# Attention of 16 small heads: masked fp32 keys in four row groups, probabilities as stationary operand, one output product

## The edit

The queries and keys are kept in fp32. The queries stay as projected; of the keys four copies are kept, and copy t holds only the 8 features of head t in each group of 32 (the others are multiplied by zero). A scores product then contracts 32 rows, of which 8 count. Query-major, one product of 512 columns makes the four heads of a row group; key-major there are 16 products as before. The output product has a head's probabilities as stationary operand and its 8 value columns with a ones column as the 9 moving ones; a reciprocal and one multiplication on VectorE then give token-major heads for each sequence. At the end the heads are transposed, copied and projected once with the compacted output weights `WXO`. The selection matrices and value windows go. The diff, cut to its core:

```diff
-        WX = sb("WX", [P, 5, P])
+        WX = sb("WX", [P, 3, P])
+        WXO = sb("WXO", [P, P])
...
-        DUP = sb("DUP", [P, 4 * GROUPS, P], F32R)
+        PLACE = sb("PLACE", [P, 4])
...
-        qs = per_stream("qs", [P, GROUPS, N], F32R)
-        ks = per_stream("ks", [P, GROUPS, N], F32R)
-
-        vz = per_stream("vz", [P, GROUPS * DIAG])
+        qn = per_stream("qn", [P, N])
+        km = per_stream("km", [P, 4, N])
+
+        va = per_stream("va", [P, ROWS, HEADS, WIDE])
+        ht = per_stream("ht", [P, ROWS, P])
+        rden = per_stream("rden", [P, HEADS])
...
-                act.dma_start(WX[:, :, :], wx).then_inc(setup["wx"], 16)
+                act.dma_start(WX[:, :, :], wx[:, 0:3, :]).then_inc(setup["wx"], 16)
+                for g in range(4):
+                    act.dma_start(WXO[SPAN * (2 * (g % 2) + g // 2):SPAN * (2 * (g % 2) + g // 2 + 1), :],
+                                  wx[2 * SPAN * (g % 2):2 * SPAN * (g % 2) + SPAN, 3 + g // 2, :]).then_inc(
+                        setup["wx"], 16)
...
+                nc.vector.tensor_reduce(PLACE[:, :], IDENT.rearrange("p (a t d) -> p t a d", t=4, d=HEAD), AX.XY,
+                                        ALU.add)
...
+                    nc.gpsimd.memset(va[s][:, :, :, :], 1.0)
...
-                    for s in both:
-                        for tile in inv[s]:
-
-                            nc.gpsimd.memset(tile, 0.0)
-                    for b in range(ROWS):
-                        for s in both:
-                            pool.wait_ge(sig["v_kept"][s], 1)
-                            if b:
-
-                                pool.wait_ge(sig["pv"][s], b)
-                            nc.gpsimd.tensor_copy(windows(s, 0), vals[s][:, b, :].rearrange(
-                                "p (t g d) -> p t g d", g=4, d=HEAD)).then_inc(
-                                sig["windows"][s], 1)
...
-                    def scores(s, rows_of, cols_of, toks):
-                        for t in range(GROUPS):
-                            for g in range(4):
-                                part = slice(32 * g, 32 * g + 32)
-                                last = nc.tensor.matmul(ps[s][:, g, t * P:(t + 1) * P], rows_of[s][part, t, toks],
-                                                        cols_of[s][part, t, toks], start=False, stop=t == GROUPS - 1,
-                                                        skip_group_check=True)
-                        return last
...
-                    for which in range(2):
-                        for s in both:
-
-                            pe.wait_ge(sig["high"][s], which + 1)
-                            pe.wait_ge(sig["low"][s], which + 1)
-                            if which == 0:
-
-                                pe.wait_ge(sig["v_kept"][s], 1)
-                                pe.wait_ge(sig["k_kept"][s], 1)
-                            for t in range(GROUPS):
-                                if which == 1:
-
-                                    pe.wait_ge(sig["dup_out2" if t % 2 else "dup_out"][s], t // 2 + 1)
-                                at = 2 * GROUPS * which + t
-                                nc.tensor.matmul(ps[s][:, t, :], DUP[:, at, :], hi[s][:, :], start=True, stop=False)
-                                nc.tensor.matmul(ps[s][:, t, :], DUP[:, at + GROUPS, :], lo[s][:, :], start=False,
-                                                 stop=True).then_inc(sig["dup"][s], 1)
...
-                            pe.wait_ge(sig["dup_out"][s], GROUPS)
-                            pe.wait_ge(sig["dup_out2"][s], GROUPS)
+                            pe.wait_ge(sig["q_kept"][s], 1)
+                            pe.wait_ge(sig["k_kept"][s], 1)
+                            pe.wait_ge(sig["v_kept"][s], 1)
...
-                        scores(s, qs, ks, toks).then_inc(sig["s_ready"][s], 1)
+                        for g in range(4):
+                            part = slice(32 * g, 32 * g + 32)
+                            last = nc.tensor.matmul(ps[s][:, g, :].rearrange("p (t k) -> p t k", t=4),
+                                                    qn[s][part, toks], km[s][part, :, toks], start=False, stop=True,
+                                                    skip_group_check=True)
+                        last.then_inc(sig["s_ready"][s], 1)
...
-                        scores(s, ks, qs, slice(b * P, (b + 1) * P)).then_inc(sig["st_ready"][s], 1)
+                        toks = slice(b * P, (b + 1) * P)
+                        for t in range(4):
+                            for g in range(4):
+                                part = slice(32 * g, 32 * g + 32)
+                                last = nc.tensor.matmul(ps[s][:, g, t * P:(t + 1) * P], km[s][part, t, toks],
+                                                        qn[s][part, toks], start=False, stop=t == 3,
+                                                        skip_group_check=True)
+                        last.then_inc(sig["st_ready"][s], 1)
...
                     def weighted(s, b):
 
                         pe.wait_ge(sig["probs"][s], b + 1)
-                        pe.wait_ge(sig["windows"][s], b + 1)
                         for g in range(4):
-                            for t in range(GROUPS):
-                                at = 64 * (4 * t + g)
-                                half = 64 * (g % 2)
-                                last = nc.tensor.matmul(
-                                    ps[s][half:half + 64, 0, (g // 2) * P:(g // 2 + 1) * P],
-                                    vz[s][:, at:at + 64], probs[s][:, g, t * P:(t + 1) * P],
-                                    start=g < 2 and t == 0, stop=t == GROUPS - 1, skip_group_check=True)
+                            for t in range(4):
+                                h = 4 * g + t
+                                at = WIDE * (8 * (h % 2) + 4 * (h % 4 // 2) + h // 4)
+                                last = nc.tensor.matmul(ps[s][:, 0, at:at + WIDE],
+                                                        probs[s][:, g, t * P:(t + 1) * P], va[s][:, b, h, :],
+                                                        start=h == 0, stop=True, skip_group_check=True)
                         last.then_inc(sig["pv"][s], 1)
...
-                        pe.wait_ge(sig["divided"][s], 1)
-                        token_major(s, heads[s][0], WX[:, 3, :], 1, True, False)
-                        pe.wait_ge(sig["divided"][s], 2)
-                        token_major(s, heads[s][1], WX[:, 4, :], 1, False, True).then_inc(sig["attn"][s], 1)
+                        pe.wait_ge(sig["heads_out"][s], ROWS)
+                        transposes(s, ht, 0).then_inc(sig["hT"][s], 1)
+                    for s in both:
+                        pe.wait_ge(sig["hT_out"][s], 1)
+                        token_major(s, hT[s], WXO[:, :], 1).then_inc(sig["attn"][s], 1)
...
+                        act.wait_ge(sig["kT"][s], 1)
+                        for t in range(4):
+                            last = nc.scalar.activation(km[s][:, t, :], ps[s][:, 2, :], ACT.Identity,
+                                                        scale=PLACE[:, t:t + 1])
+                        last.then_inc(sig["k_kept"][s], 1)
                         act.wait_ge(sig["vT"][s], 1)
-                        nc.scalar.activation(vals[s][:, :, :], ps[s][:, 3, :].rearrange("p (b c) -> p b c", b=ROWS),
+                        nc.scalar.activation(va[s][:, :, :, 0:HEAD].rearrange("p b h d -> p (b h) d"),
+                                             ps[s][:, 3, :].rearrange("p (h d) -> p h d", d=HEAD),
                                              ACT.Identity).then_inc(sig["v_kept"][s], 1)
-                    for which in range(2):
-                        for s in both:
-                            if which == 0:
-                                act.wait_ge(sig["qT"][s], 1)
-                            else:
-
-                                act.wait_ge(sig["low"][s], 1)
-                                act.wait_ge(sig["k_kept"][s], 1)
-                                act.wait_ge(sig["dup"][s], GROUPS)
-                            source = ps[s][:, 1, :] if which == 0 else mv[s][:, :]
-                            nc.scalar.activation(hi[s][:, :], source, ACT.Identity).then_inc(sig["high"][s], 1)
-                            if which == 0:
-                                act.wait_ge(sig["kT"][s], 1)
-                                nc.scalar.activation(mv[s][:, :], ps[s][:, 2, :], ACT.Identity).then_inc(
-                                    sig["k_kept"][s], 1)
-                        for s in both:
-                            dst = ks if which else qs
-                            for t in range(0, GROUPS, 2):
-                                act.wait_ge(sig["dup"][s], GROUPS * which + t + 1)
-                                nc.scalar.activation(dst[s][:, t, :], ps[s][:, t, :], ACT.Identity).then_inc(
```

(131 more changed lines are left out.)

## What the kernel has to compute

```python
# EMBED = 128, NHEAD = 16, HEAD_DIM = 8, SQ = SKV = 128
q = proj(query, Wq, SQ)        # (x @ W.T) cut into 16 heads of 8 features
k = proj(key, Wk, SKV)
v = proj(value, Wv, SKV)
scores = jnp.einsum('bhqd,bhkd->bhqk', q, k) / np.sqrt(HEAD_DIM)
scores = scores + attention_bias[:, None, None, :]
probs = jax.nn.softmax(scores, axis=-1)
out = jnp.einsum('bhqk,bhkd->bhqd', probs, v)
out = out.transpose(0, 2, 1, 3).reshape(B, SQ, EMBED)
return out @ Wo.T
```

## Where the time went without the edit

| what | value |
|---|---|
| median of 3 runs | 1834.55 us |
| span of the profiled execution | 1837.3 us |
| TensorE matmul (PE) busy | 1269.7 us, 69% |
| TensorE weight load (PEld) busy | 844.3 us, 46% |
| VectorE (DVE) busy | 1209.3 us, 66% |
| ScalarE (ACT) busy | 817.5 us, 44% |
| GpSimd (POOL) busy | 149.4 us, 8% |
| granted TensorE clock, mean | 0.814 of full |

### Profiler output for the unedited kernel

One profiled execution on the slowest core, in us unless ns is written; L12 is line 12 of the kernel. 1 busy time (PEld: TensorE's weight loads), 2 busy tenths in 40 slices (PEclk: granted clock), 3 DMA queues, 4 the chain that ended last, 5 costly groups with the idle time before them and its releaser, 6 DMA issues. The chain is left out here.

```text
span 1837.3 us, 19644 instructions
## 1 busy us (share of the span) xinstructions
PE 1269.7 (69%) x6976; PEld 844.3 (46%) x6976; DVE 1209.3 (66%) x3077; ACT 817.5 (44%) x1290; POOL 149.4 (8%) x185
## 2 busy tenths in 40 slices
PE   1766677789266667688836676769864666776986
PEld 1434356455144445655514444565542344465553
DVE  6888753565688865356568886535666888644565
ACT  2554444534255544544335554445424445444542
POOL 2000010010100001000000000000010000100001
PEclk8877787989588778789958787779886788877998
DMA  4000000000000000000000000000000000000000
GB/s 171 1 0 1 6 18 1 1 1 1 24 1 1 0 6 18 1 1 1 1 24 1 1 0 17 7 1 1 1 5 21 1 1 0 23 1 1 1 1 12
DMA packets 14828, 17.13 MB, mean 9 GB/s; under 512 B 2158, under 2 KB 11516, under 8 KB 14588
## 3 DMA queue, kind: packets, MB, share of 16 engines
q1 hardware_dynamic: 13852, 10.40, 1.9%
q10 hardware_dynamic: 864, 5.31, 0.8%
HBM read 13.61 MB, written 2.10 MB: 9 GB/s over the span
## 5 line engine op out<-in xcount | busy, mean ns | idle before, releaser
L400 PE MATMUL ps<-CONST,xn 128*128 128x128 f32 x320 | 82.1, 414 | 280.1 <-DVE xn L847 179.9
L410 PE MATMUL ps<-mk,W 128*128 128x512 f32 x320 | 193.2, 742 | 59.1 <-DVE mk L862 59.1
L400 PEld LDWEIGHTS ps<-CONST,xn 128*128 128x128 f32 x320 | 53.9, 206 | 299.8 <-DVE xn L847 183.9
L369 POOL TENSOR_TENSOR rstd<-veps,HALF 128x4 f32<-128x4 f32 x96 | 99.1, 1032 | 1125.8 <-DVE veps L839 961.3
L642 ACT ACTIVATE hp<-ps,VECS 128x512 f32<-128x512 f32 x64 | 49.8, 778 | 270.5 <-PE ps L400 270.5
L987 DVE TENSOR_REDUCE smax<-ps 128x16 f32<-128x2048 f32 x32 | 73.2, 2287 | 105.7 <-PE ps L466 105.7
L405 PE MATMUL ps<-W,kf 128*128 128x128 f32 x1024 | 127.4, 278 | 16.9 <-ACT kf L652 16.9
L410 PEld LDWEIGHTS ps<-mk,W 128*128 128x128 f32 x320 | 71.2, 236 | 146.9 <-issue 135.7
L410 PE MATMUL ps<-mr,WE 128*128 128x512 f32 x256 | 131.7, 640 | 0.0
L405 PEld LDWEIGHTS ps<-W,kf 128*128 128x128 f32 x1024 | 119.0, 192 | 23.1 <-ACT kf L652 23.1
L847 DVE TENSOR_SCALAR xn<-x,mvar,rstd 128x128 f32<-128x128 f32 x320 | 89.2, 361 | 29.0 <-POOL rstd L369 26.9
(11 more groups left out here) (179 smaller groups left out, 2676.7 us busy)
## 6 DMA issues: line engine op xcount, KB each, us to landing
W<-wl ACTq DMA_DIRECT2D x4, 832.0 KB, 7.5
x<-xs SPq DMA_DIRECT2D x10, 256.0 KB, 3.2
ctxs<-ctxT SPq DMA_DIRECT2D x8, 256.0 KB, 3.6
kf<-bias_rows SPq DMA_DIRECT2D x8, 256.0 KB, 2.8
out<-xn SPq DMA_DIRECT2D x8, 256.0 KB, 2.3
WE<-we ACTq DMA_DIRECT2D x1, 1536.0 KB, 13.7
kf<-dup SPq DMA_DIRECT2D x2, 512.0 KB
WX<-wx ACTq DMA_DIRECT2D x1, 320.0 KB, 10.2
```

The lines of the kernel that those rows point to most:

```text
L369: nc.gpsimd.tensor_tensor(rstd[s][:, :], veps[s][:, :], HALF[:, :], ALU.pow).then_inc(sig["rstd"][s], 1)
L400: last = nc.tensor.transpose(ps[s][:, bank, b * P:(b + 1) * P], src[s][:, b, :], IDENT)
L410: return nc.tensor.matmul(ps[s][:, bank, :], w, src, start=start, stop=stop)
```

## Measured

New time over old: 1.0565, so slower.

The changed kernel takes 1938.34 us (median of 4 runs, 1937.89 to 1938.85) against 1834.1 us before, +104.2 us; the ratio is 1.0565, with a 95% interval of 1.055 to 1.058. The prediction said 1876 us and a range up to 1945 us: the direction came out, and the forecast loss was less than half of the measured one (43 against 104 us).

A forecast was written before the change was run, and what follows sets the result against it. It took TensorE alternating with the reduction over 16 attention rounds as the path: 6.7 us a round adds 107 us, less 64 saved over four pairs, so 43 us slower: 1876 us, range 1825 to 1945 us.

The forecast's parts named there:

- Duplication removed: Start of each pair's attention: duplication of queries and keys, 10.6 us, leaves the path; twelve earlier ScalarE copies replace it.
- End of the attention: Last product to residual addition: transposes, one copy and one projection, about 3 us, replace logs, inverses, divisions; saves about 5 us.
- Scores: Each round, fp32 two-pass scores: query-major 2.1 us against 0.57, key-major some 1.7 against 0.6, each +1.5 us.
- Output product: Each round, 128 loaded columns for nine moving ones at the router's 0.116 us each: +3.5 us for both streams.
- The sum of 6.7 us a round: Time added per attention round by fp32 scores of both kinds and output products; 107 us over 16 rounds.
- The named way to end faster: Nine-column products at, say, 0.07 us and fully overlapping fp32 row groups: rounds add about 2.5 us, time 1811 us.

## Looking back

### Why the direction was right and the size was wrong

**Main cause.** The kernel became 104.2 us slower because the new output products, with 128 stationary probability columns and nine moving value columns, are busy 221.2 us against 100.6 before: +120.6 us over 16 rounds, and TensorE goes into them from the scores and out of them into the next ones with no more than 0.22 us idle, so they lie on the path. Two things make this. An instruction now loads 128 stationary columns instead of 64, and those loads set the pace: with only 64 of them (half of the output left out) the 64 instructions of a round took 7.00 us instead of 13.82, at the same clock, and the kernel 1829.96 us. And the granted clock stayed at 0.50, 1.2 GHz, in every round: with 128 moving columns in place of nine it rose to 1.00 inside the products, which then took 144.3 us, and the kernel 1841.02 us. Each of the two alone takes back nearly the whole loss (108.4 and 97.3 us), so they multiply and are not shares of a sum. The output side put alone into the kernel before gave 1942.11 us, the score side alone 1822.86 us.

**Duplication removed: right.** Without the products that spread the queries and keys over 32 partitions a head, the prediction had 10.6 us saved a pair up to the first scores. They start at 244.37 instead of 258.65 us; 2.56 us of that come from before the attention (the key projection starts at 233.49 instead of 236.05), which leaves 11.7 us for the first stream. The second stream's scores start at 247.65 instead of 259.55, which leaves 9.3.

**End of the attention: right.** Without logs, inverses and divisions behind the last round, it had about 5 us saved a pair; the stretch from the last output product to the residual addition went from 8.05 to 3.75 us, 4.3 saved.

**Scores: the sum was near, by luck.** The prediction let the two fp32 passes of a head group block the other groups too, so that the query-major scores would take five passes, 2.1 us, and the key-major ones some 1.7 us; 3.2 us more a round. With only the score side changed, all eight query-major passes took 1.03 us at the full clock and the 32 key-major instructions 1.06 us. A round there (the mean distance of the output products of the first pair) grew from 15.5 to 17.0 us, by 1.5, and that kernel is 12.4 us faster than before. In the changed kernel a round grew from 15.5 to 25.9 us. Of these 10.4 us the output products are 7.5, which leaves 2.9, near the forecast 3.2, but for another reason: the scores run at the half clock there, 1.91 us for each kind.

**Output product: the step that failed.** The prediction took the price of the router products behind the attention (128 stationary and six moving columns, 16 in 1.85 us, 0.116 us each) and set the new output products at it, "at full clock": 3.5 us more a round. As a price at that clock it was sound: with 128 moving columns the instructions started 0.112 us apart once the granted clock was 1.00. What failed was to suppose that the changed stage would have the clock. The products ran at half clock, 0.216 us each (13.82 / 64): +7.5 us a round, not +3.5. Over 16 rounds that is 120.6 against 56 us, 64.6 us more, and the forecast was short by 61. The router could not show this. Its 16 products in the kernel before follow 512-column ones, and the granted clock is 1.00 all through them (339.80 to 341.65 us). Nor could the old output product show it, in which the clock came back after some 5 us. The measured time lies inside the stated range, 7 us below its end, but the prediction names nothing that would bring it there; that is luck too.

**Smaller slips.** The old product's 64 instructions of the last round were split at the start of a copy, 319.28 us. The second stream's 32 began at 318.60 and took 2.59 us, and at the full clock the instructions started 0.067 us apart, not 0.06. The sum of 6.7 us a round counts the 0.2 us that the prediction lets hide under the reduction, and key-major scores of 1.7 instead of 0.6 us would add 1.1 us for each stream, 2.2 and not 1.5. And 1834.55 us and 43 make 1877.6, not 1876. None of these accounts for the miss.

**The parts do not quite add up.** Output side +106.9 and score side -12.4 give +94.5 us; the whole is +104.2, or +103.1 against the 1835.26 us that the two were compared with. The distances of the output products show where the rest is. In the first pair a round takes 15.5 us before, 23.9 with the output side alone (+8.4), 17.0 with the score side alone (+1.5) and 25.9 with both (+10.4): 0.6 us more than the two together, some 9 us over 16 rounds (an estimate). The new product leaves a clock of 0.50 behind it, and the fp32 scores, of two passes each, pay for that: the query-major ones take 59.0 us behind the new product and 36.5 us behind the old one.

**The named way to end faster** asked for nine-column products at 0.07 us and fully overlapping row groups. The second came true, the first did not: 0.216 us.

**Load and arrangement.** The page "TensorE: Matmul & The Clock Gate" of the Trainium skill, section "LDWEIGHTS (loading the stationary operand)", has the load's time go by the columns and not by the contraction rows. On the columns the kernel with 64 of them agrees, 7.00 against 13.82 us; no run changed the rows alone. Its formula gives 107 ns for 128 columns (an estimate, 128 / 1.2). The runs show 112 ns from one instruction to the next at a granted clock of 1.00 but 213 ns at 0.50, so here the pace of the loads followed the clock. The page "TensorEngine Tiling (Array Packing)" of the Trainium skill, section "When to Use Tiling", advises for a narrow moving operand to swap it with the stationary one and tile the columns. The kernel before has that arrangement, values stationary in 64-column halves, and the trace agrees: 100.6 us against 221.2.

### What to carry to other kernels

With a wide and a narrow operand, try the narrow one as the loaded operand and stream the wide one: here a product paid for its 128 loaded columns alike with nine and with 128 streamed ones, 0.213 us from one to the next at the half clock. When a price is taken from another stage, take the granted clock of that stage with it, and ask whether the changed stage will have it; here the products with nine moving columns did not get it in any of 16 rounds. And time the halves of such a change apart: the score half alone was 0.7% faster here and was hidden by the other.

### What the runs showed of the hardware that was not expected

TensorE was busy without a gap for 13.8 us with nine-column products and was granted 0.50 of the clock all along, in the changed kernel and with the old scores alike. With 128 moving columns and the same loads, the granted clock went from 0.50 to 0.98 in the third stretch of 2 us and the kernel got 97.3 us faster: more streamed work took less time. With 64 stationary and nine moving columns the clock stayed at 0.50 over 7.00 us too, where the old product, with 64 stationary and 128 moving ones, was back at full after some 5 us. So what told here was the number of moving columns; being busy in the profile's sense did not by itself bring the clock back. No width between nine and 128 was run. The advice of the page "TensorE: Matmul & The Clock Gate" of the Trainium skill, in "Why this matters for your kernels", to keep TensorE continuously busy for full throughput, was not enough in this case: the measurement decides.

The second surprise is that fp32 products in four row groups overlap although each is two passes on the same rows: eight 512-column passes took 1.03 us at the full clock, where one alone takes 0.43.
